# First attention of a two-layer model: loop written out, scores on row halves, values on column halves

## What was changed

The loop is written out for all 32 tiles. q is stored twice, on both halves of the partitions, and k's chunks of 512 alternate between the halves, so that each score matmul uses 64 rows. Bias and maximum are one vector instruction, which writes the negated biased scores into the buffer of the weights, and the exponential works in place with scale -1. Values times weights has v as the stationary operand and the transposed weights as the moving one, with even blocks in partitions 0 to 63 and odd ones in 64 to 127; both halves are copied out in one instruction and added by the projection, whose weights stand twice. The division by the sum moves behind the projection, into the instruction that adds its bias. The transposes and the value products of one tile are interleaved by chunk. Lines removed from the loop, which stand above, are left out.

```diff
-            qT = sb("a0qT", [D, B * N], F32, c)
-            kT = sb("a0kT", [P, B * N], F32, c)
+            qT = sb("a0qT", [P, B * N], F32, c)
+            kT = sb("a0kT", [P, B * N // 2], F32, c)
             v = sb("a0v", [P, TILES, D], F32, c)
-            qs = [sb(f"a0qs{k}", [P, P], F32, c) for k in range(2)]
             prob = [sb(f"a0prob{k}", [P, N], F32, c) for k in range(2)]
             probT = sb("a0probT", [P, N], F32, c)
-            biased = sb("a0biased", [P, N], F32, c)
             nmax = [sb(f"a0nmax{k}", [P, 1], F32, c) for k in range(2)]
             rsum = [sb(f"a0rsum{k}", [P, 1], F32, c) for k in range(2)]
             rinv = [sb(f"a0rinv{k}", [P, 2], F32, c) for k in range(2)]
-            ob = sb("a0ob", [P, D], F32, c)
-            obT = sb("a0obT", [D, P], F32, c)
+            obT = [sb(f"a0obT{k}", [P, P], F32, c) for k in range(2)]
             S = ps("a0S", [P, N], F32, c)
             tp = [ps(f"a0tp{k}", [P, CH], F32, c) for k in range(2)]
             mix = [ps(f"a0mix{k}", [P, CH], F32, c) for k in range(2)]
-            O, OT, PR = mix[0][:, 0:D], mix[1][0:D, P:2 * P], mix[1][:, 0:D]
-
+            half = (slice(0, D), slice(D, P))
...
                     for g in range(TILES * P // CH):
                         if g >= 2:
-                            pe.wait_ge(s_qkc, 2 * (g - 1))
+                            pe.wait_ge(s_qkc, 3 * (g - 1))
                         nc.tensor.matmul(tp[g % 2][:, :], w0[:, 0:2 * D], xT[:, g * CH:(g + 1) * CH],
                                          start=True, stop=True).then_inc(s_qk, 1)
...
                 def _(act):
+                    act.wait_ge(s_w, 16 * nload)
                     for g in range(TILES * P // CH):
                         act.wait_ge(s_qk, g + 1)
-                        for k, dst in ((0, qT), (1, kT)):
-                            nc.scalar.activation(dst[0:D, g * CH:(g + 1) * CH], tp[g % 2][k * D:(k + 1) * D, :],
-                                                 ACT.Identity, bias=qkb[:, k:k + 1]).then_inc(s_qkc, 1)
+                        for rows in half:
+                            nc.scalar.activation(qT[rows, g * CH:(g + 1) * CH], tp[g % 2][0:D, :],
+                                                 ACT.Identity, bias=qkb[rows, 0:1]).then_inc(s_qkc, 1)
+                        rows = half[g % 2]
+                        nc.scalar.activation(kT[rows, g // 2 * CH:(g // 2 + 1) * CH], tp[g % 2][D:P, :],
+                                             ACT.Identity, bias=qkb[rows, 1:2]).then_inc(s_qkc, 1)
 
                 @block.vector
                 def _(dve):
                     nc.vector.memset(w0[D:P, :], 0.0).then_inc(s_pad, 1)
-                    for pad in (kT, qs[0], qs[1]):
-                        nc.vector.memset(pad[D:P, :], 0.0)
...
-            names = "s_qs s_scores s_read s_max s_prob s_tp s_tpc s_o s_ob s_obt s_obs s_proj s_link s_done"
-            (s_qs, s_scores, s_read, s_max, s_prob, s_tp, s_tpc, s_o, s_ob, s_obt, s_obs, s_proj, s_link,
-             s_done) = (sem("a0" + n, c) for n in names.split())
+            names = "s_scores s_read s_prob s_tp s_tpc s_pv s_obs s_proj s_link s_rinv s_done"
+            s_scores, s_read, s_prob, s_tp, s_tpc, s_pv, s_obs, s_proj, s_link, s_rinv, s_done = (
+                sem("a0" + n, c) for n in names.split())
             block = c.enter_context(nc.Block())
...
+
+            @block.tensor
+            def _(pe):
+                def scores(i):
+                    if i > 0:
+                        pe.wait_ge(s_read, i)
+                    for q in range(NCH):
+                        k = i // BT * (N // 2) + q // 2 * CH
+                        last = nc.tensor.matmul(S[:, q * CH:(q + 1) * CH], qT[half[q % 2], i * P:(i + 1) * P],
+                                                kT[half[q % 2], k:k + CH], start=True, stop=True)
+                    last.then_inc(s_scores, 1)
+
+                def turned(i, q):
+                    if NCH * i + q >= 2:
+                        pe.wait_ge(s_tpc, NCH * i + q - 1)
+                    for m in range(4):
+                        last = nc.tensor.transpose(tp[q % 2][:, m * P:(m + 1) * P],
+                                                   prob[i % 2][:, (4 * q + m) * P:(4 * q + m + 1) * P], ident[:, :])
+                    last.then_inc(s_tp, 1)
+
+                def gained(i, q):
+                    if i >= 2 and q == 0:
+                        pe.wait_ge(s_done, i - 1)
+                    pe.wait_ge(s_tpc, NCH * i + q + 1)
+                    for m in range(4 * q, 4 * q + 4):
+                        last = nc.tensor.matmul(mix[i % 2][half[m % 2], 0:P], v[:, i // BT * BT + m, :],
+                                                probT[:, m * P:(m + 1) * P], start=(m < 2), stop=(m >= BT - 2))
+                    last.then_inc(s_pv, 1)
+
+                def project(i):
+                    pe.wait_ge(s_obs, i + 1)
+                    nc.tensor.matmul(mix[i % 2][:, P:P + D], obT[i % 2][:, :], wp[:, :], start=True, stop=True
+                                     ).then_inc(s_proj, 1)
+
+                scores(0)
+                for i in range(TILES):
+                    if i + 1 < TILES:
+                        scores(i + 1)
+                    pe.wait_ge(s_prob, i + 1)
+                    turned(i, 0)
+                    turned(i, 1)
+                    if i > 0:
+                        project(i - 1)
+                    for q in range(NCH):
+                        gained(i, q)
+                        if q + 2 < NCH:
+                            turned(i, q + 2)
+                project(TILES - 1)
 
             @block.scalar
             def _(act):
                 nc.scalar.preload_act_table(ACT.Exp)
 
...
+                def weights(i):
+                    act.wait_ge(s_read, i + 1)
+                    nc.scalar.activation(prob[i % 2][:, :], prob[i % 2][:, :], ACT.Exp, bias=nmax[i % 2][:, :], scale=-1.0,
+                                         accum_out=rsum[i % 2][:, :]).then_inc(s_prob, 1)
+
+                def collect(i):
+                    act.wait_ge(s_pv, NCH * (i + 1))
+                    if i >= 2:
+                        act.wait_ge(s_proj, i - 1)
+                    nc.scalar.activation(obT[i % 2][:, :], mix[i % 2][:, 0:P], ACT.Copy).then_inc(s_obs, 1)
+
+                weights(0)
+                for i in range(TILES):
                     for q in range(NCH):
                         act.wait_ge(s_tp, NCH * i + q + 1)
+                        if i > 0:
+                            act.wait_ge(s_pv, NCH * (i - 1) + q + 1)
                         nc.scalar.activation(probT[:, q * CH:(q + 1) * CH], tp[q % 2][:, :], ACT.Copy).then_inc(s_tpc, 1)
...
+                        if q == 0 and i > 0:
+                            collect(i - 1)
+                    if i + 1 < TILES:
+                        weights(i + 1)
+                collect(TILES - 1)
 
             @block.vector
             def _(dve):
                 link = Link(dve, s_link)
 
...
+                def soften(i):
                     dve.wait_ge(s_scores, i + 1)
...
+                    if i >= 2:
+                        dve.wait_ge(s_tp, NCH * (i - 1))
+                    at = REACH - i % BT * P
+                    nc.vector.tensor_tensor_reduce(prob[i % 2][:, :], S[:, :], table[:, at:at + N], -1.0, -LOWEST,
+                                                   ALU.add, ALU.min, nmax[i % 2][:, :]).then_inc(s_read, 1)
+
+                def inverse(i):
+                    dve.wait_ge(s_prob, i + 1)
+                    link(nc.vector.reciprocal(rinv[i % 2][:, 0:1], rsum[i % 2][:, :]))
+                    link(nc.vector.tensor_tensor(rinv[i % 2][:, 1:2], rinv[i % 2][:, 0:1], scale, ALU.mult))
 
                 def projected(i):
                     dve.wait_ge(s_proj, i + 1)
...
+                    nc.vector.scalar_tensor_tensor(dest[:, i, :], mix[i % 2][:, P:P + D], rinv[i % 2][:, 1:2], proj_bias,
+                                                   ALU.mult, ALU.add).then_inc(s_done, 1)
+
+                soften(0)
+                for i in range(TILES):
+                    if i + 1 < TILES:
+                        soften(i + 1)
+                    if i > 0:
                         projected(i - 1)
...
+                    inverse(i)
                 projected(TILES - 1)
...
-            qkb = sb("qkb", [D, 3], F32, l0)
+            qkb = sb("qkb", [P, 3], F32, l0)
             w0 = sb("w0", [P, 3 * D], F32, l0)
-            wp = sb("wp", [D, D], F32, l0)
+            wp = sb("wp", [P, D], F32, l0)
             ao = sb("ao", [P, TILES, D], F32, l0)
...
-                biased_attention(c, [(w0[0:D, :], A["L0_attn_qkv_w"]), (wp[:, :], A["L0_attn_proj_w"]),
-                                     (qkb[:, :], A["qkv_b_cols"])], w0, wp, qkb, vecs[:, 2, :], vecs[:, 3, :],
+                biased_attention(c, [(w0[0:D, :], A["L0_attn_qkv_w"])] +
```

(28 more changed lines are left out.)

## The computation

```python
def _L0_attn_ref(x, ln1_g, ln1_b, qkv_w, qkv_b, bias_table, scale, proj_w, proj_b, ln2_g, ln2_b):
    B, N, C = x.shape                      # 2, 2048, 64
    h = _layernorm(x, ln1_g, ln1_b)
    qkv = h @ qkv_w + qkv_b
    q, k, v = jnp.split(qkv, 3, axis=-1)
    coords = jnp.arange(N)
    rel_idx = coords[None, :] - coords[:, None] + (N - 1)
    rel_bias = bias_table[rel_idx]
    attn = jnp.einsum('bnc,bmc->bnm', q, k) + rel_bias
    attn = jax.nn.softmax(attn, axis=-1) * scale
    out = jnp.einsum('bnm,bmc->bnc', attn, v)
    out = out @ proj_w + proj_b
    return _layernorm(out, ln2_g, ln2_b)
```

## Where the time went without the edit

| what | value |
| --- | --- |
| median of 3 runs | 4678.26 us (4676.45 to 4686.54) |
| the profiled execution | 4686.7 us, span 4685.0 us |
| PE busy in the span | 3564.7 us, 76% |
| DVE, ACT, POOL busy | 69%, 52%, 62% |
| first attention, projections of q, k, v | 81 to 103 us from the start |
| first attention, the 32 tiles | 103 to 430 us |
| stretch of 104 to 421 us (317 us) | PE busy 306.75, DVE 168.93, ACT 147.52, POOL 0 us; granted clock 0.99 |
| an eviction of q or k, 64x512, on ACT | 0.68 us |
| a copy of transposed weights, 128x512, on ACT | 0.595 us, two together 1.09 us |

### Profiler output for the unedited kernel

The page is one execution under the profiler, slowest core; times in us unless marked ns, Lnnn a source line. Parts: engine busy times, 40 slices in busy tenths (PEclk is TensorE's granted clock), DMA queues, the critical chain, the costliest instruction groups (busy, mean ns, idle before and its releaser), DMA issues.

```text
span 4685.0 us, 70352 instructions
## 1 busy us (share of the span) xinstructions
PE 3564.7 (76%) x22060; PEld 2651.2 (57%) x22060; DVE 3211.7 (69%) x10433; ACT 2435.3 (52%) x6577; POOL 2901.8 (62%) x2938
## 2 busy tenths in 40 slices
PE   3996345667888888777878888788888877788887
PEld 1775324445565556555666666556556655566666
DVE  4556134477877878877777777877787877777742
ACT  2444121145455566555666665555556655566665
POOL 2000223355676777777777777777677777777774
PEclk9998667788978999989899999887899898889997
DMA  3000110133444444433433343444444334343341
GB/s 37 0 0 0 36 17 6 28 87 101 115 105 105 109 112 99 88 88 89 85 89 84 88 92 103 116 112 105 105 107 115 88 88 88 88 88 84 84 90 30
DMA packets 244415, 368.85 MB, mean 79 GB/s; under 512 B 63008, under 2 KB 164000, under 8 KB 243936
## 3 DMA queue, kind: packets, MB, share of 16 engines
q0 software_dynamic: 93184, 187.88, 21.6%
q1 hardware_dynamic: 150880, 176.75, 12.2%
HBM read 359.10 MB, written 5.31 MB: 78 GB/s over the span
## 4 chain that ended last, share of the span: by engine, by line
POOL 28%; PE 16%; DVE 15%; issue 11%; ACT 7%; DMA 1%; ACTq 0%; POOLq 0%; SPq 0%; DVEq 0%
POOL rowbuf L1321 28%; ACT rowbuf L1531 4%; PE dense L1396 4%; PE mix L1454 4%; DVE acc L1757 4%; DVE grown L1750 3%; DVE nearest L1711 2%; PE S L1428 1%; PE S L1377 1%; ACT grown L1512 1%; ACT probT L1564 1%; PE S L1379 1%; PE S L1381 1%; PE S L1380 1%; DVE found L1708 1%
## 5 line engine op out<-in xcount | busy, mean ns | idle before, releaser
L1321 POOL DMA_INDIRECT rowbuf<-in_memory,row x2816 | 2764.2, 982 | 1069.4 <-issue 849.5
L1750 DVE SCALAR_TENSOR_TENSOR grown<-S,grown 128x384 f32<-128x384 f32 (+1 forms) x768 | 456.1, 594 | 721.8 <-ACT grown L1512 720.7
L1531 ACT ACTIVATE rowbuf<-rowbuf,mixw 128x128 f32<-128x128 f32 x2816 | 859.0, 393 | 143.3 <-DMA rowbuf<-in_memory,row 141.5
L1396 PE MATMUL dense<-xn,grown 128*128 128x128 f32 x5120 | 814.0, 304 | 128.7 <-DVE grown L1750 126.4
L1396 PEld LDWEIGHTS dense<-xn,grown 128*128 128x128 f32 x5120 | 740.0, 216 | 189.2 <-DVE grown L1750 119.8
L1512 ACT ACTIVATE grown<-S 128x384 f32<-128x384 f32 (+1 forms) x768 | 394.5, 519 | 674.8 <-PE S L1381 672.8
L1454 PE MATMUL mix<-vals,probT 128*128 128x64 f32 x4352 | 585.1, 283 | 124.9 <-ACT probT L1564 124.5
L1757 DVE TENSOR_REDUCE acc<-rowbuf 128x128 f32<-128x2048 f32 x176 | 645.1, 3665 | 46.4 <-ACT rowbuf L1531 45.9
L1428 PE MATMUL S<-keys,qh 64*128 64x512 f32 (+3 forms) x1280 | 429.1, 631 | 293.6 <-DVE grown L1750 289.5
L1454 PEld LDWEIGHTS mix<-vals,probT 128*128 128x128 f32 x4352 | 544.3, 198 | 187.2 <-ACT probT L1564 187.2
L1564 ACT ACTIVATE probT<-tp 128x512 f32<-128x512 f32 (+3 forms) x640 | 322.2, 532 | 186.0 <-PE tp L1446 185.2
(11 more groups left out here) (298 smaller groups left out, 5246.3 us busy)
## 6 DMA issues: line engine op xcount, KB each, us to landing
xn<-in_memory SPq DMA_DIRECT2D x256, 384.0 KB
xn<-in_memory SPq DMA_DIRECT2D x128, 512.0 KB
rowbuf<-in_memory,row POOLq DMA_INDIRECT x2816
slots_in<-xT SPq DMA_DIRECT2D x2, 640.0 KB, 8.5
xe<-slots_in SPq DMA_DIRECT2D x2, 640.0 KB, 4.8
slots_out<-ye SPq DMA_DIRECT2D x8, 160.0 KB, 1.8
w<-in_L_ffn_w SPq DMA_DIRECT2D x2, 512.0 KB, 6.2
out<-h SPq DMA_DIRECT2D x32, 32.0 KB
```

The source lines that it names most:

```text
L1321: pool.indirect_dma_start(rowbuf[g % RING][:, m, :], None, A["memory"], bass.IndirectOffsetOnAxis(ap=row[t % 3][:, hd, m:m + 1], axis=0)). ...
L1396: last = nc.tensor.matmul(dense[:, i * W:(i + 1) * W], grown[u % 2][:, (m * ND + i) * P:(m * ND + i + 1) * P], table(n)[:, i, j % (2 * UJ) ...
L1531: last = nc.scalar.activation(rows, rows, ACT.Copy, scale=mixw[t % 3][:, hd, m:m + 1])
L1750: nc.vector.scalar_tensor_tensor(to, S[:, b:b + wide], TOPK + 0.5, to, ALU.is_gt, ALU.mult).then_inc(s_widec, 1)
```

## Measured

The kernel now needs 1.7% less time.

| | before | after |
| --- | --- | --- |
| median | 4677.35 us (4667.62 to 4686.54, 4 runs) | 4596.72 us (4593.75 to 4606.42, 4 runs) |
| ratio | | 0.9831, 95% interval 0.9806 to 0.9857 |
| span of the profiled execution | 4685.0 us | 4592.0 us |
| one row tile, scores to scores | 9.95 us | 7.49 us |

A forecast was written before the change was run, and what follows sets the result against it. A new chain through exponential, transposes, copies and values was to bound each first-attention tile at likeliest 7.6 us, 2.35 us less, 75 us in 32 tiles; 4678 - 75 + 6 = 4609 us, range 4578 to 4642 us.

The forecast's parts named there:

- The scores on row halves: First attention, each row tile: four matmul pairs on 64 rows each, 1.8 us of scores where there were about 3.5 us.
- The values on column halves: First attention, each row tile: 32 passes of 128 moving columns, 3.5 us, or near 1.8 us if the halves overlap.
- The changes of array shape: TensorE in each row tile: about 0.15 us per change between matmul shapes; seven changes put at 1.0 us.
- the closing chain: Each row tile: exponential 2.2 us, first transposes 0.7, copies and collection 1.4, later chunks 3.0 to 4.2; total 7.3 to 8.5.
- TensorE alone: Each row tile of the first attention: TensorE's own work after the change, without the chain, about 6.5 us.
- The fused bias and maximum: First attention: no term in the sum; VectorE said to have slack with two passes of 2.3 us a tile.
- The cost ahead of the tiles: Before the tile loop: eight more evictions of 0.68 us and two small loads give back 6 us.

## Afterwards

### Why the prediction was right, and where it missed

The new kernel took 4597 us against 4677 before; 4609 us had been forecast, with a range of 4578 to 4642. The main cause of the 80 us is TensorE's time in the 32 row tiles of the first attention, cut from 9.95 to 7.49 us a tile by running matmuls in pairs on halves of the array. With the row halves of the scores undone a tile took 9.06 us, with the column halves of the values undone 8.88 us, with both undone 10.44 us: the two costs add (1.57 + 1.38 = 2.95), as they should if TensorE sets the pace in all of these kernels. With both undone the kernel took 4697 us beside 4684 for the kernel before (ratio 1.0027, 1.0007 to 1.0047), so the written-out loop, the interleaving by chunk, v as stationary operand and the fused vector pass together bring nothing by themselves.

**The scores on row halves: right.** Eight score passes on 64 rows had been put at 1.8 us instead of 3.5. They took 1.92 us up to the next matmul, and 3.54 us on 128 rows. Put alone into the kernel before, with its loop written out, they cut the tile to 8.50 us and the kernel to 4638 us (ratio 0.9908, 0.9877 to 0.9938). In the trace of the new kernel these passes start two at a time, 0.007 us apart, and the pairs stand 0.42 us apart, where single passes on 128 rows stand 0.43 us apart: two passes on halves take the time of one on 128 rows.

**The values on column halves: left open by the forecast.** It said 3.5 us if the halves do not overlap and 1.8 if they do. They do: eight passes with the change of shape took 0.59 us on both halves and 1.02 us on one, 0.054 us a pass less. Of the two steps, to swap the operands and to use both halves, the swap is worth little here and the halves nearly all: swapped, a pass on one half is about 0.11 us, as before, when 32 passes took 3.62 us (208.93 to 212.55).

**The changes of array shape: right in size.** They had been put at 0.15 us each, from two short passes of the projection that took 0.37 us between two changes. Eight value passes of 0.054 us make 0.43, and the next transposes began at 0.59; eight score passes, a pair each 0.42 us, make 1.69, and the next shape began at 1.92. So 0.16 and 0.2 us, seven times a tile: by this estimate 1.1 us that the halves do not give back. Not every change of the form showed such a gap: in the kernel before, the turn of the output (128*64, at 206.09) came 0.43 us after the last score pass on 128*128, the pace of the scores, and the first transpose 0.11 us after it (206.20). The projection was no clean source for the price: in the new kernel it has the shape of the transposes ahead of it, starts after a wait instead, and takes the same 0.36 us.

**The step that missed: the exponential on the closing chain.** TensorE alone was said to need 6.5 us a tile, though the terms named for it (1.8 of scores, 2.1 of transposes, 0.4 of projection, 1.8 of values, 1.0 of changes) add up to 7.1; it needs about 6.7. A chain of exponential, transposes and copies was said to set 7.3 to 8.5. The exponential is not on the path. TensorE makes the next tile's scores under it: in the new kernel its sum was read by 212.46 and the transposes began at 213.04, after the last score. With scores 1.6 us longer the tile grew by 1.57 us, while the exponential had ended 2.2 us early. What does bind is TensorE's own work of about 6.7 us, with two waits of 0.42 us (for the collected output) and 0.34 us (for the last copy). That the forecast of 7.6 us came near 7.49 is in part luck. Where the chain had 2.2 us of exponential, TensorE spends 2.5 us on the last chunk of values and the next scores (218.02 to 220.53); where it had 5.4 us of transposes, copies and values, 5.0 us passed (213.04 to 218.02). The two errors nearly cancel.

**The fused bias and maximum: right that it is off the path.** It was left out of the sum. With two vector passes in the new kernel the tile stayed at 7.49 us, and the kernel at a ratio of 0.9835 to the kernel before, against 0.9831.

**The cost ahead of the tiles: 6 us forecast, about 4 us as a rule, 12 in one profile.** From the first projection to the first scores the kernel before took 21.7 us (81.39 to 103.10):

```profile
81.39 4.68 PE L219 MATMUL a0tp<-xT,w 128*128 128x512 f32 x6 [4.14 <-DMA qkb<-in_qkv_b_cols]
...
93.18 7.25 PE L223 MATMUL a0S<-w,xT 128*128 128x64 f32 x64
103.10 6.47 PE L313 MATMUL a0S<-a0kT,a0qs 128*128 128x512 f32 x8 [2.67 <-ACT a0qs L277]
```

The same code as the new one took 24.2 us (83.16 to 107.37) in the kernel with two vector passes, and so did the three kernels with halves undone. The projections took 4.1 us more for the third eviction in each group, where eight evictions had been put at 5.4; the staging of q ahead of the first scores fell away, which gave back 1.6 us and was not in the forecast. With two more loads the wait for the loads grew from 4.14 to 5.34 us; with one more, in the kernel with row halves alone, it was 4.72. In the new kernel's own profile it took 31.3 us, since the products of v ran at a granted clock of 0.50 (100 to 115 us) and took 13.75 us; in the kernel with row halves undone they ran at 1.00 (100 to 108 us) and took 7.25. That is one execution; four others with the same pace ahead of these products did not show it.

**The sum.** In the profiles the tiles went from 327.4 us (103.10 to the last bias at 430.5) to 246.0 us (115.39 to 361.4), 81.4 less, of which 78.7 are 32 times 2.46. The part ahead gave back 12.3, so that the first attention ended 69 us earlier. With the usual 4 us in place of 12.3 it would be 77 us, near the 80.6 of the medians, whose interval is 67 to 91 us. Of the 93 us between the two profiled spans another 26 lie in the last stage, whose instructions are the same:

```profile
786.00:4614.00 3828.00, 3071.62 (x19170) 2289.88 (x19169) 2810.99 (x9666) 2182.62 (x6140) 2765.32 (x2816) 0.89 0.40 93
```

This is that stage in the kernel with two vector passes. It took 3828 us at a granted clock of 0.89, with the fast attention; the kernel before took 3825 at 0.90 and the new one 3799 at 0.91. The other five profiles lie between, and the shortest are those at 0.91. The stage thus varies by 29 us from execution to execution, along with TensorE's clock and not with the change, and a saving of a few microseconds elsewhere drowns in it.

**Not tried.** Column halves were not run in the old order, with all transposes ahead of all values. That order has three changes of shape a tile in place of seven; at 0.15 us each the interleaving by chunk would cost 0.6 us, an estimate. With row halves alone the old order had the shorter tile, 8.50 us against 8.88. Whether the new kernel would be faster without the interleaving stays open.

### What to carry to other kernels

Where TensorE sets the pace and one side of a matmul is 64, try it in pairs on alternating halves, rows for a contraction of 64 and columns for an output of 64. Here that took eight score passes from 3.54 to 1.92 us and eight value passes from 1.02 to 0.59 us; 0.2 and 0.16 us of the shorter times went with the change of shape. The two kinds of half were worth 1.6 and 1.4 us of a 10 us tile, and were the whole gain. Look for what TensorE does while another engine's long instruction runs before putting that instruction on a chain; an exponential that had ended 2.2 us before TensorE came to its result, and a second vector pass of 2.29 us beside a tile of 7.49 us, cost nothing that the tile shows. Where a stage that the change does not touch varies by 29 us between executions, judge by the distance from tile to tile in the trace.

### What was not expected of the hardware

The products of v, 64 passes, took 7.25 us in seven of eight profiles and 13.75 us in one, with the granted clock at 0.50, though four others had the same pace of matmuls and waits ahead of it. The clock also stood at 0.59 from 83 to 90 us with the row halves undone, at 0.58 from 82 to 89 us where VectorE copied q, and at 1.00 from 83 to 100 us with both kinds of half undone. So the fall of TensorE's clock in the new kernel's single profile can't be put down to the code that was changed. The fused vector instruction, which reads the scores, adds the bias, negates, stores and keeps the minimum, took 2.29 us on 128x2048, no more than the plain addition, with 0.08 us to read the result.
